# A Runge-Kutta time loop: the p sum moved to ScalarE and GpSimd, squares and cubes made 256 columns wide, evictions before clips, one z sum in PSUM

**Profiler page.** The page is one execution under the profiler, slowest core; times in us unless marked ns, Lnnn a source line. Parts: engine busy times, 40 slices in busy tenths (PEclk is TensorE's granted clock), DMA queues, the critical chain, the costliest instruction groups (busy, mean ns, idle before and its releaser), DMA issues.

```text
span 1983.3 us, 37692 instructions
## 1 busy us (share of the span) xinstructions
PE 1838.2 (93%) x14471; PEld 1372.2 (69%) x14471; DVE 1078.5 (54%) x2639; ACT 808.9 (41%) x1827; POOL 380.9 (19%) x301
## 2 busy tenths in 40 slices
PE   6999799899999999999999999999999995699888
PEld 6999676477567747765775677477667742488887
DVE  3444322453635554564545555454635545699998
ACT  2444343244334334333443443253334321266666
POOL 0266300140013004000400210040004004022222
PEclk9999799899999999999999999999999997799999
DMA  9225133031111301310311112022102000000000
GB/s 336 94 95 222 43 129 128 1 128 65 65 65 64 128 1 65 128 64 2 128 65 64 65 73 120 1 82 112 65 16 113 2 9 0 1 17 17 17 17 23
DMA packets 22577, 140.40 MB, mean 71 GB/s; under 512 B 1964, under 2 KB 9864, under 8 KB 17800
## 3 DMA queue, kind: packets, MB, share of 16 engines
q1 hardware_dynamic: 22408, 138.07, 17.8%
HBM read 120.90 MB, written 17.17 MB: 70 GB/s over the span
## 4 chain that ended last, share of the span: by engine, by line
issue 50%; PE 31%; DVE 9%; POOL 8%; DMA 1%; ACT 1%; SPq 0%; POOLq 0%; DVEq 0%; ACTq 0%
PE bank L741 7%; POOL rstd L552 7%; PE bank L690 4%; PE bank L680 4%; PE bank L792 3%; PE bank L981 3%; PE bank L974 3%; DVE arena L1520 3%; DVE arena L1532 1%; PE bank L785 1%; PE bank L814 1%; POOL arena L597 1%; PE bank L751 1%; POOL arena L572 1%; DMA arena<-in_L_cond_ada_w 1%
## 5 line engine op out<-in xcount | busy, mean ns | idle before, releaser
L1051 ACT ACTIVATE arena<-bank,col 128x512 f32<-128x512 f32 x448 | 306.8, 687 | 468.8 <-PE bank L741 312.7
L741 PE MATMUL bank<-xm_high,w_ring 128*128 128x512 f32 x1024 | 332.3, 400 | 4.0 <-DVE xm_low L1393 4.0
L552 POOL TENSOR_TENSOR rstd<-spread,minus_half 128x4 f32<-128x4 f32 x24 | 24.3, 1011 | 1111.1 <-DVE spread L1326 955.3
L792 PE MATMUL bank<-arena,w_out 128*128 128x512 f32 x512 | 228.2, 598 | 0.0
L741 PEld LDWEIGHTS bank<-xm_high,w_ring 128*128 128x128 f32 x1024 | 193.3, 189 | 47.2 <-DVE xm_low L1393 4.4
L741 PE MATMUL bank<-xm_low,w_ring 128*128 128x512 f32 x512 | 200.3, 391 | 0.0
L552 POOL TENSOR_TENSOR rstd<-ss,minus_half 128x32 f32<-128x32 f32 x32 | 172.8, 5427 | 109.4 <-DVE ss L1399 109.4
L1370 DVE STREAM_TRANSPOSE arena<-arena 32x512 f32<-32x512 f32 x256 | 179.9, 703 | 8.6
L792 PEld LDWEIGHTS bank<-arena,w_out 128*128 128x128 f32 x512 | 94.6, 190 | 114.3 <-issue 111.3
L741 PE MATMUL bank<-w_ring,xm_high 128*128 128x512 f32 x512 | 161.4, 396 | 0.0
L1051 ACT ACTIVATE arena<-bank 128x512 f32<-128x512 f32 x176 | 104.0, 595 | 125.4 <-PE bank L741 78.6
(11 more groups left out here) (138 smaller groups left out, 2883.2 us busy)
## 6 DMA issues: line engine op xcount, KB each, us to landing
w_ring<-w_parts SPq DMA_DIRECT2D x32, 3072.0 KB, 10.9
w_parts<-arena SPq DMA_DIRECT2D x24, 512.0 KB, 2.6
arena<-in_L_cond_qkv_w SPq DMA_DIRECT2D x12, 512.0 KB, 10.6
arena<-in_x SPq DMA_DIRECT2D x4, 1024.0 KB, 8.3
out_x<-arena SPq DMA_DIRECT2D x32, 128.0 KB, 1.7
w_out<-in_L_cond_out_w SPq DMA_DIRECT2D x1, 2048.0 KB, 18.5
w_f<-in_L_cond_ffn_w SPq DMA_DIRECT2D x2, 1024.0 KB, 15.5
arena<-in_L_cond_ada_w SPq DMA_DIRECT2D x1, 1536.0 KB, 14.3
```

Source lines behind the costliest of these rows:

```text
L552: pool.tensor_tensor(dst, src, minus_half[:, 0:n], ALU.pow).then_inc(dst_ready.sem, 1)
L741: last = mm(ps[:, :], narrow(c, n), wide(c, w), start=((c, n, w) == (0, 0, 0)), stop=((c, n, w) == last_pass))
L792: last = mm(y_bank[c][:, :], w_out[:, QUAD * q + h, c * P:(c + 1) * P], oT[:, h, :], start=(q == 0 and h == 0), stop=(q == QUADS - 1 and h ...
L1051: act.activation(dst, ps[:, 0:width], func, **kw).then_inc(ring.emptied_sem["act"], 1)
```

**Timings so far.**

| | us |
|---|---|
| median of 3 runs | 1986.27 (1984.89 to 1988.27) |
| profiled execution: device time | 1985.07 |
| profiled execution: span of its trace | 1983.3 |
| one step of the scan in the trace (first w0 product 1900.32 to the next 1908.19) | 7.87 |

**Task.**

```python
DT, EPSILON, ALPHA, BETA, CLAMP = 0.01, 0.08, 0.7, 0.8, 20.0
def _derivative(q, p, drive, coupling, bias):
    i_couple = jnp.tanh(q) @ coupling.T
    dq = q - q ** 3 / 3.0 - p + drive + i_couple + bias
    dp = EPSILON * (q + ALPHA - BETA * p)
    return (dq, dp)
def _rk4_step(q, p, drive, coupling, bias):
    dq1, dp1 = _derivative(q, p, drive, coupling, bias)
    dq2, dp2 = _derivative(q + 0.5 * DT * dq1, p + 0.5 * DT * dp1, drive, coupling, bias)
    dq3, dp3 = _derivative(q + 0.5 * DT * dq2, p + 0.5 * DT * dp2, drive, coupling, bias)
    dq4, dp4 = _derivative(q + DT * dq3, p + DT * dp3, drive, coupling, bias)
    q_next = q + DT / 6.0 * (dq1 + 2 * dq2 + 2 * dq3 + dq4)
    p_next = p + DT / 6.0 * (dp1 + 2 * dp2 + 2 * dp3 + dp4)
    return (clip(q_next, -CLAMP, CLAMP), clip(p_next, -CLAMP, CLAMP))
# scanned over T with q0 = p0 = cond and drive = x[:, t]; x = x + all q_next
```

**Patch.** The p sum: q0, q1 and q2 are each scaled by ScalarE into a tile of its own, and GpSimd adds the three to the scaled p; VectorE makes only the last sum with q3. ScalarE squares both halves in one instruction of 256 columns into one bank, and VectorE makes v with one of 256. The two last evictions come before the two clips. The partial sums of z are kept in a PSUM bank, and the last of them, with q2, moves from before the third cube and eviction to behind them. On TensorE the product of q0 for stage 1 moves to the head of the step, before the w0 product. GpSimd's output sum moves from the end of its step to the beginning.

```diff
@@ -313,12 +313,13 @@
         v_wide = view("v_wide", V_WIDE, H * T).rearrange("p (h n) -> p h n", h=H)
 
         q_of = [view(f"q{i}", 256 * i, 256).rearrange("p (c b) -> p c b", c=C) for i in range(4)]
-        names = ("drive0", "drive1", "tanh", "v", "p0", "p_raw", "w0", "y1", "y2", "z", "p_scaled", "q_scaled", "p_sum", "outT")
+        names = ("drive0", "drive1", "tanh", "v", "p0", "p_raw", "w0", "y1", "y2", "z", "p_scaled", "q_scaled0", "p_sum", "outT", "q_scaled1", "q_scaled2")
         net = {n: view(n, 1024 + 256 * k, 256).rearrange("p (c b) -> p c b", c=C) for k, n in enumerate(names)}
         drive_of = (net["drive0"], net["drive1"])
         q0_ident, q1_ident = view("q0_ident", 7424, P), view("q1_ident", 7552, P)
+        assert 1024 + 256 * len(names) <= 7424
         out_rows = view("out_rows", 8192, 256)
-        sq_bank, raw_bank = (bank[6], bank[7]), bank[5]
+        sq_bank, raw_bank, z_bank = bank[6], bank[5], bank[7]
 
         o2T = sb("o2T", [P, C, P])
         shift_col = sb("shift_col", [P, C])
...
@@ -598,14 +599,16 @@
 
             def net_step(t, par, before, ahead):
 
-                pool.wait_ge(q_scaled_ready.sem, q_scaled_ready.at(t, 1))
-                pool.wait_ge(p_scaled_ready.sem, p_scaled_ready.at(t, 1))
-                pool.wait_ge(z_ready3.sem, z_ready3.at(t, 2))
-                pool.tensor_tensor(net["p_sum"], net["p_scaled"], net["q_scaled"], ALU.add).then_inc(p_sum_ready.sem, 1)
-
-                pool.wait_ge(z_ready3.sem, z_ready3.at(t, 4))
+                pool.wait_ge(z_ready3.sem, z_ready3.at(t, 1))
                 if before is not None:
                     sum_out(before)
+                pool.wait_ge(p_scaled_ready.sem, p_scaled_ready.at(t, 1))
+                pool.wait_ge(q_scaled_ready.sem, q_scaled_ready.at(t, 1))
+                pool.tensor_tensor(net["p_sum"], net["p_scaled"], net["q_scaled0"], ALU.add).then_inc(p_sum_ready.sem, 1)
+                for k in (1, 2):
+                    pool.wait_ge(q_scaled_ready.sem, q_scaled_ready.at(t, k + 1))
+                    pool.wait_ge(p_sum_ready.sem, p_sum_ready.at(t, k))
+                    pool.tensor_tensor(net["p_sum"], net["p_sum"], net[f"q_scaled{k}"], ALU.add).then_inc(p_sum_ready.sem, 1)
                 if ahead is not None:
                     pool.wait_ge(drive_ready.sem, drive_ready.at(ahead, C))
                     first_w(ahead, 1 - par)
@@ -984,14 +987,16 @@
 
             def net_step(t, before):
                 even, odd = bank[0:2], bank[2:4]
+
                 if before is not None:
                     turn_out(before)
+                pe.wait_ge(q_ready.sem, q_ready.at(t, C))
+                add_tile(odd, q0_ident, q_of[0], True)
                 pe.wait_ge(w0_ready.sem, w0_ready.at(t, 1))
                 add_tile(even, ident[:, :], net["w0"], True)
                 couple(t, 0, even)
                 pe.wait_ge(y1_ready.sem, y1_ready.at(t, 1))
-                add_tile(odd, ident[:, :], net["y1"], True)
-                add_tile(odd, q0_ident, q_of[0], False)
+                add_tile(odd, ident[:, :], net["y1"], False)
                 couple(t, 1, odd)
                 pe.wait_ge(y2_ready.sem, y2_ready.at(t, 2))
                 add_tile(even, ident[:, :], net["y2"], True)
@@ -1198,12 +1203,11 @@
                     for c in range(C):
                         act.wait_ge(q_ready.sem, q_ready.at(t, C * i + c + 1))
                         act.activation(net["tanh"][:, c, :], q_of[i][:, c, :], ACT.Tanh).then_inc(tanh_ready.sem, 1)
-                    for c in range(C):
-                        act.activation(sq_bank[c][:, 0:B], q_of[i][:, c, :], ACT.Square, scale=(STEP[i] / 3) ** 0.5).then_inc(sq_ready3.sem, 1)
-                    if i == 0:
-                        scaled(t, q_of[0], "q_scaled", P_NEXT["q0"], q_scaled_ready, (q_ready.sem, q_ready.at(t, C)))
-                        if before is not None:
-                            send_out(before)
+                    act.activation(sq_bank[:, 0:C * B], q_of[i].rearrange("p c b -> p (c b)"), ACT.Square, scale=(STEP[i] / 3) ** 0.5).then_inc(sq_ready3.sem, 1)
+                    if i < 3:
+                        scaled(t, q_of[i], f"q_scaled{i}", P_NEXT[f"q{i}"], q_scaled_ready, (q_ready.sem, q_ready.at(t, C * i + C)))
+                    if i == 0 and before is not None:
+                        send_out(before)
                     if i == 1 and ahead is not None:
                         drive(ahead, 1 - par)
                     if i == 3 and ahead is not None:
@@ -1519,18 +1523,20 @@
 
                 dve.scalar_tensor_tensor(dst, src, coef, other, ALU.mult, ALU.add).then_inc(done.sem, 1)
 
-            def cubed(t, i, c):
-
-                dve.wait_ge(sq_ready3.sem, sq_ready3.at(t, C * i + c + 1))
-                dve.scalar_tensor_tensor(net["v"][:, c, :], sq_bank[c][:, 0:B], -OWN[i], q_of[i][:, c, :], ALU.add, ALU.mult).then_inc(v_ready.sem, 1)
-
-            def raised(t, i, c):
-
-                dve.wait_ge(v_ready.sem, v_ready.at(t, C * i + c + 1))
-                dve.wait_ge(coupled.sem, coupled.at(t, C * i + c + 1))
-                dst = q_of[i + 1][:, c, :] if i < 3 else raw_bank[:, c * B:(c + 1) * B]
-                dve.scalar_tensor_tensor(dst, bank[2 * (i % 2) + c][:, 0:B], STEP[i], net["v"][:, c, :], ALU.mult, ALU.subtract)\
-                   .then_inc((q_ready if i < 3 else q_raw_ready).sem, 1)
+            def cubed(t, i):
+
+                dve.wait_ge(sq_ready3.sem, sq_ready3.at(t, i + 1))
+                dve.scalar_tensor_tensor(net["v"].rearrange("p c b -> p (c b)"), sq_bank[:, 0:C * B], -OWN[i], q_of[i].rearrange("p c b -> p (c b)"),
+                                         ALU.add, ALU.mult).then_inc(v_ready.sem, 1)
+
+            def raised(t, i):
+
+                dve.wait_ge(v_ready.sem, v_ready.at(t, i + 1))
+                for c in range(C):
+                    dve.wait_ge(coupled.sem, coupled.at(t, C * i + c + 1))
+                    dst = q_of[i + 1][:, c, :] if i < 3 else raw_bank[:, c * B:(c + 1) * B]
+                    dve.scalar_tensor_tensor(dst, bank[2 * (i % 2) + c][:, 0:B], STEP[i], net["v"][:, c, :], ALU.mult, ALU.subtract)\
+                       .then_inc((q_ready if i < 3 else q_raw_ready).sem, 1)
 
             def clip_q(t, c):
 
@@ -1540,51 +1546,41 @@
             def net_step(t, par, before):
 
                 x_now, p0, z, p_sum = drive_of[par], net["p0"], net["z"], net["p_sum"]
+                z_sum = z_bank[:, 0:C * B].rearrange("p (c b) -> p c b", c=C)
 
                 dve.wait_ge(drive_ready.sem, drive_ready.at(t, C))
                 dve.wait_ge(p_ready.sem, p_ready.at(t, 1))
                 mix(net["y1"], p0, EXTRA[1]["p0"], x_now, y1_ready)
                 mix(net["y2"], p0, EXTRA[2]["p0"], x_now, y2_ready)
-                mix(z, p0, EXTRA[3]["p0"], x_now, z_ready3)
-                cubed(t, 0, 0)
-                cubed(t, 0, 1)
-                raised(t, 0, 0)
-                raised(t, 0, 1)
+                cubed(t, 0)
+                raised(t, 0)
 
                 dve.wait_ge(y2_ready.sem, y2_ready.at(t, 1))
                 mix(net["y2"], q_of[0], EXTRA[2]["q0"], net["y2"], y2_ready)
+                mix(z_sum, p0, EXTRA[3]["p0"], x_now, z_ready3)
+                cubed(t, 1)
+                raised(t, 1)
+
                 dve.wait_ge(z_ready3.sem, z_ready3.at(t, 1))
-                mix(z, q_of[0], EXTRA[3]["q0"], z, z_ready3)
-                cubed(t, 1, 0)
-                cubed(t, 1, 1)
-                raised(t, 1, 0)
-                raised(t, 1, 1)
-
+                mix(z_sum, q_of[0], EXTRA[3]["q0"], z_sum, z_ready3)
                 dve.wait_ge(z_ready3.sem, z_ready3.at(t, 2))
-                mix(z, q_of[1], EXTRA[3]["q1"], z, z_ready3)
-                dve.wait_ge(p_sum_ready.sem, p_sum_ready.at(t, 1))
-                mix(p_sum, q_of[1], P_NEXT["q1"], p_sum, p_sum_ready)
+                mix(z_sum, q_of[1], EXTRA[3]["q1"], z_sum, z_ready3)
+                cubed(t, 2)
+                raised(t, 2)
+
                 dve.wait_ge(q_ready.sem, q_ready.at(t, 3 * C))
                 dve.wait_ge(z_ready3.sem, z_ready3.at(t, 3))
-                mix(z, q_of[2], EXTRA[3]["q2"], z, z_ready3)
-                cubed(t, 2, 0)
-                cubed(t, 2, 1)
-                raised(t, 2, 0)
-                raised(t, 2, 1)
-
-                dve.wait_ge(p_sum_ready.sem, p_sum_ready.at(t, 2))
-                mix(p_sum, q_of[2], P_NEXT["q2"], p_sum, p_sum_ready)
+                mix(z, q_of[2], EXTRA[3]["q2"], z_sum, z_ready3)
                 dve.wait_ge(q_ready.sem, q_ready.at(t, 4 * C))
                 dve.wait_ge(p_sum_ready.sem, p_sum_ready.at(t, 3))
                 mix(net["p_raw"], q_of[3], P_NEXT["q3"], p_sum, p_raw_ready)
-                cubed(t, 3, 0)
+                cubed(t, 3)
                 dve.wait_ge(p_raw_ready.sem, p_raw_ready.at(t, 1))
```

(11 more changed lines are left out.)

**Estimate beforehand.** The prediction took the scan's loop of matmuls, eviction and tanh as the bound. Adding 0.4 and 0.45 us gave about 0.85 us a step, 27 us over 31 repetitions: 2012 us, range 2000 to 2024.

**Outcome.** New time over old: 1.0135, so slower.

The changed kernel takes 2013.55 us in the median of 4 runs (2012.16 to 2015.13), the kernel before 1986.97 us: a ratio of 1.0135, 95% interval [1.0117, 1.0153]. One step of the scan went from 7.87 to 8.77 us in the traces; 31 repetitions of 0.90 us are 28 us, and the spans differ by 27.1 us (1983.3 to 2010.4). The scan's first w0 on GpSimd starts at 1722.86 us before and 1723.09 after, so the loss lies in the scan.

What follows compares the result with a forecast made beforehand.

Steps and rivals of the forecast that it cites:

- First place: Head of each step: TensorE's q0 add needs both clips, delaying coupling 0.55 us; 0.15 VectorE wait returns, so +0.4 us.
- Nothing back from the second stage: Second stage, from which the q0 add is taken: tanh ends last there, so no time comes back.
- Second place: Behind the third eviction: z sum 0.42 us, add 0.44, coupling near 1906.8 not 1906.20; less 0.13 lag, +0.45 us.
- The sum: Both places together in the scan: about 0.85 us a step, 27 us over 31 repetitions.
- The loop that was named: Every Runge-Kutta stage of the scan: matmuls, VectorE's eviction, ScalarE's tanh, matmuls again; what stands in it counts.
- The way to the other side: VectorE's queue really paces the scan's loop; removed work returns 0.15 us a step net, 1982 us; not slower: faster 0.06, same 0.04.
- The clock: TensorE in the scan: a loop with more gaps could also lose clock; no size given.

**Why the prediction was right.**

The prediction was 2012 us in a range of 2000 to 2024; the kernel took 2013.55 us, 1.35% more than before.

**Main cause.** Two instructions were put into the loop of matmul, eviction and tanh: the q0 product at the head of each step, ahead of the w0 product, and the last z sum behind the third eviction. With the q0 product back in the second stage and the z sum ahead of the third eviction, and all else of the change kept, the kernel took 1985.72 us, a ratio of 0.9998 [0.9988, 1.0007] to the kernel before; with these two orders alone put into the kernel before it took 2026.66 us. So the two orders make the whole loss; in the kernel before they cost 2.0%, more than the whole change.

**First place: q0 ahead of w0.** It was argued that the first coupling product would wait for both clips and then for one product more, 0.55 us, of which 0.15 would come back since its eviction no longer waits for VectorE. The trace has +0.57 and -0.17: the coupling product starts 1.82 us behind the fourth eviction instead of 1.25, and its eviction follows in 1.05 instead of 1.22. With the q0 product alone put back, the kernel took 1994.08 us. That is 0.69 us a step less, more than the 0.40 net: the first coupling product then starts 1.08 us behind the fourth eviction, earlier than in the kernel before.

**Nothing back from the second stage.** It was argued that the stage from which the q0 product was taken is ended by tanh. First to second eviction take 1.72 us before and 1.73 after: right.

**Second place: the z sum.** It was argued that 0.42 us of VectorE and 0.44 of TensorE stand one after the other behind the third eviction, 0.6 us past tanh, less 0.13 of VectorE's lag. The trace has +0.64 and -0.11. With the sum alone put ahead of the third eviction, the kernel took 1995.13 us, 0.52 us a step less.

**The sum.** Expected 0.85 us a step, 27 us; the traces show 0.90 a step, and the spans 27.1 us more. The second place cost 0.53 net instead of about 0.45, and the second to third eviction, which the forecast left alone, became 0.04 us shorter. That 27 and 27.1 agree so closely is in part luck: 31 times 0.90 is 28 us, and the first step of the scan became 1.3 us shorter (w0 to w0 on GpSimd, 10.34 to 9.06 us).

**The loop that was named.** The forecast's loop of matmul, eviction and tanh is not quite what paced the kernel before. In the chain of waits of that trace, from 1900 to 1917 us, no tanh stands. Behind the third eviction it goes through VectorE's last two p sums (L1520), a cube and the clip of p (L1582) to GpSimd's w0 (L597), and the w0 product starts at 1908.19 when that is done:

```profile
1906.01 0.34 DVE arena L1520
...
1906.44 0.42 DVE arena L1520
...
1907.07 0.21 DVE arena L1582
...
1907.41 0.74 POOL arena L597
```

The sum holds all the same, since it was counted from the times at which the products had started, whatever released them.

**The way to the other side.** The forecast named VectorE's queue as what might pace the loop. It did hold up evictions before, by the 0.17, 0.04 and 0.11 us that came back. With the two late places in both kernels, the change's other parts make 2013.55 us of 2026.66. But of these 0.45 us a step 0.26 lie between the fourth eviction and the first coupling product, where the change puts both evictions ahead of the clips, and 0.16 between the fourth coupling product and the fourth eviction. With the places as before the other parts are worth nothing (1985.72 us beside 1985.98 of the kernel before in the same comparison). There the chain of waits runs through GpSimd's output sum, three adds of 0.73 us and w0, with VectorE's p sum, cube and clip of p between them: the p sums left VectorE, but the way to w0 became no shorter. Moving the output sum between the adds gave 1983.15 us, 0.18% less than before [0.09, 0.28]: GpSimd's order held back a little, and behind it the cube's wait for the square ends last. So several loops of nearly equal length seem to meet in a step of 7.8 us, and shortening this one gained little; the others were read from traces and not tried.

**The clock.** The forecast allowed for a lower clock on TensorE, with more gaps. It was not lost: the granted clock is 1.00 (2.4 GHz) from 1750 to 1950 us in both traces, with matmuls busy for 45.07 and 41.78 us of the last 50. Ahead of the scan, from 1650 to 1700 us, with matmuls busy for 28.95 us of 50, the trace of before has a mean of 0.69, between the two levels of 1.2 and 2.4 GHz.

**What to carry to other kernels.**

In a recurrent loop, ask of each moved instruction whether it stands between an engine's release and the next product on the loop, not how busy its engine is: 5.2 us of 50 taken off VectorE (47.86 to 42.66, in the changed kernel with the two places undone) gained nothing, while one product of 0.44 us set into the loop cost 0.57 us of each step, and a sum of 0.42 with its product of 0.44 another 0.64, of which 0.17 and 0.11 came back. An in-order queue makes a product that needs the latest input hold back one that is ready: here w0, ready at 1917.33 us, was multiplied at 1918.27. Put the ready one first. When work goes to another engine, follow that engine's own chain, and what it runs beside.

**What was not expected of the hardware.**

VectorE's p sum, with both inputs in SBUF, takes 0.42 us alone and 0.85 us when GpSimd's output sum (0.73 us, both inputs in SBUF) starts 0.17 us ahead of it; with that sum moved away it takes 0.43 us. In the kernel before with the two orders alone put in, it took 0.76 us when the output sum had started 0.36 us ahead. The z sums with one input in PSUM keep their time: two of them end to end take 0.88 us beside GpSimd's output sum, and 0.88 us where GpSimd is idle but for their first 0.06 us. The Trainium skill, SBUF - State Buffer, section "Who interferes with whom", says that a VectorE instruction with two SBUF inputs and a GpSimd instruction that reads SBUF contend for a port pair that is locked exclusively, and that one with at most one SBUF input outside the 2-port modes does not contend. The trace agrees, with 0.85 us for the one and 0.88 for two of the other. Of the 2-port modes the same section says that the other instruction is fully blocked until the first is through. Here the size is a little less than a full block: by the profile GpSimd's sum still had 0.56 us to run, which with the p sum's 0.42 makes an estimate of 0.98, not 0.85, and in the other kernel 0.48 and 0.42 make 0.90, not 0.76. The profile's ends on GpSimd are rough, so this stays open.
